# Eight graph batches, two adjacency layers: the work written out batch by batch, with the variance on GpSimd and the lower fp16 part and the output on VectorE

**Profile.** The page is one execution under the profiler, slowest core; times in us unless marked ns, Lnnn a source line. Parts: engine busy times, 40 slices in busy tenths (PEclk is TensorE's granted clock), DMA queues, the critical chain, the costliest instruction groups (busy, mean ns, idle before and its releaser), DMA issues.

```text
span 181.2 us, 4823 instructions
## 1 busy us (share of the span) xinstructions
PE 136.4 (75%) x1588; PEld 83.9 (46%) x1588; DVE 145.4 (80%) x673; ACT 89.4 (49%) x248; POOL 84.3 (47%) x75
## 2 busy tenths in 40 slices
PE   0111920799799998699889689969979995998980
PEld 0101710664377356534764247624763575354440
DVE  0788798869899999999873989998999986815433
ACT  3500151493493549445860758354944494047232
POOL 3080066068446942693168445684369316240500
PEclk9999999999975699879876996996975999699996
DMA  4799999981995269936993489648472000200023
GB/s 139 294 420 419 421 417 417 423 353 49 380 418 228 119 242 414 383 128 244 402 399 122 154 324 367 263 140 376 148 315 116 0 2 0 116 0 0 35 84 116
DMA packets 8005, 42.51 MB, mean 235 GB/s; under 512 B 1297, under 2 KB 1681, under 8 KB 3889
## 3 DMA queue, kind: packets, MB, share of 16 engines
q1 hardware_dynamic: 6048, 37.88, 52.5%
q10 hardware_dynamic: 1872, 4.27, 6.0%
q0 software_dynamic: 64, 0.13, 0.2%
HBM read 38.08 MB, written 4.19 MB: 233 GB/s over the span
## 4 chain that ended last, share of the span: by engine, by line
DVE 63%; issue 14%; PE 14%; ACT 4%; DMA 2%; DVEq 1%; ACTq 0%
DVE prod_sb L413 17%; DVE st_sb L396 13%; DVE x_sb L476 10%; PE GT L785 8%; DVE gv_sb L454 4%; DVE px_sb L497 3%; DVE gv_sb L458 3%; DMA x_sb<-x 2%; PE Y L798 2%; ACT h_sb L594 2%; PE HS L756 1%; DVE sm_sb L399 1%; PE R L739 1%; PE Q L739 1%; DVE df_sb L400 1%
## 5 line engine op out<-in xcount | busy, mean ns | idle before, releaser
L785 PE MATMUL GT<-adj_sb,hi_sb 128*128 128x512 bf16 x128 | 56.9, 445 | 0.2 <-DVE lo_sb L506 0.2
L785 PE MATMUL GT<-adj_sb,lo_sb 128*128 128x512 bf16 x128 | 56.3, 440 | 0.0
L316 POOL TENSOR_TENSOR out_sb<-px_sb,pos_sb 128x512 f32<-128x512 f32 x14 | 18.3, 1306 | 36.9 <-DVE px_sb L497 31.1
L396 DVE BATCH_NORM_STATS2 st_sb<-x_sb 128x6 f32<-128x128 f32 x128 | 26.3, 278 | 6.0 <-issue 3.6
L413 DVE SCALAR_TENSOR_TENSOR prod_sb<-r_sb,wa_sb 128x128 f32<-128x128 f32 x128 | 30.6, 303 | 0.2 <-issue 0.2
L594 ACT ACTIVATE h_sb<-x_sb,nb_sb,rs_sb 128x128 f32<-128x128 f32 x64 | 26.2, 480 | 1.6 <-POOL nb_sb L307 1.6
L577 ACT ACTIVATE r_sb<-x_sb,nm_sb 128x128 f32<-128x128 f32 x64 | 19.5, 387 | 10.5 <-DVE nm_sb L402 8.0
L798 PE MATMUL Y<-w1t_sb,gt_sb 128*128 128x128 f32 x128 | 19.7, 302 | 4.8 <-ACT gt_sb L608 4.8
L305 POOL TENSOR_TENSOR rs_sb<-v_sb,half_sb 128x8 f32<-128x8 f32 x8 | 13.2, 1648 | 21.6 <-DVE v_sb L490 21.6
L785 PEld LDWEIGHTS GT<-adj_sb,hi_sb 128*128 128x128 f16 x128 | 14.0, 109 | 19.8 <-issue 8.6
L785 PEld LDWEIGHTS GT<-adj_sb,lo_sb 128*128 128x128 f16 x128 | 13.8, 108 | 19.1 <-issue 8.1
(11 more groups left out here) (70 smaller groups left out, 161.8 us busy)
## 6 DMA issues: line engine op xcount, KB each, us to landing
adj_sb<-adj SPq DMA_DIRECT2D x32, 1024.0 KB, 7.0
x_sb<-x SPq DMA_DIRECT2D x8, 512.0 KB, 8.9
out<-out_sb ACTq DMA_DIRECT2D x7, 512.0 KB, 2.7
out<-out_sb ACTq DMA_DIRECT2D x2, 256.0 KB, 2.0
w0t_sb<-w0t ACTq DMA_DIRECT2D x1, 64.0 KB, 4.0
bw_sb<-bias_w SPq DMA_DIRECT2D x1, 64.0 KB, 5.3
w_sb<-w POOLq DMA_DIRECT2D x1, 64.0 KB, 5.6
b_sb<-bias SPq DMA_DIRECT2D x1, 64.0 KB, 6.0
```

The source lines that it names most:

```text
L316: nc.gpsimd.tensor_tensor(out_sb[t.slot][:, blocks, :], px_sb[:, blocks, :], pos_sb[:, blocks, :], ALU.add).then_inc(out_ready, 1)
L396: ins = nc.vector.bn_stats(st[:, u, :], src[:, u, :])
L785: ins = mm(GT[:, h, :], part[t.slot][:, c, :], adj_hi[t.slot][:, HT * h:HT * (h + 1), c, :], start=(c == 0 and part is hi_sb), stop=(c == ...
```

**Starting point.**

| what | value |
|---|---|
| the profiled execution's own time (the span, first to last instruction) | 181.2 us |
| median of the runs | 184.89 us |
| busy: PE, DVE, ACT, POOL | 136.4, 145.4, 89.4, 84.3 us |
| chain that ended last: DVE, issue, PE | 63%, 14%, 14% of the span |
| chain, first `prod` of a step, three steps in a row | starts at 46.72, 65.85 and 84.77 us |
| chain, last `g_sb` of the first layer | 151.51 us |
| 16 `GT` matmuls of the last batch in the chain | 3.79 us |
| mean granted TensorE clock | 0.888 of full speed |
| bytes moved | 42.51 MB, mean 235 GB/s |

**Computes.**

```python
h = jnp.maximum(_layernorm(x), 0.0)
XW = h @ W0
s_j = XW @ a[0, :f];  s_i = XW @ a[0, f:]
den = jnp.exp(s_i[:, :, None] + s_j[:, None, :] + bias_a)
num = A @ den
att = jnp.where(num != 0, den / num, 0.0)
x = x + A @ (att @ XW) + bias_W
h = jnp.maximum(_layernorm(x), 0.0)
g = A @ (h @ W1.T) + bias1
x = x + jnp.where(g >= 0, g, prelu_a * g)
```

**Change tried.** The kernel is rewritten. The hardware loop is gone: every batch is written out, and semaphores are counted from zero. The second normalisation works in halves of four blocks (attention sum, statistics, variance, normalise). Sums of the statistics, variance and the inverse root go to GpSimd for both layers, as do the two differences that split `e` and the set-up of the bias. `lo` moves from GpSimd to VectorE. The final sum moves from GpSimd to VectorE too, as one instruction that takes the positive branch straight from PSUM, so ScalarE's `pos` copy is gone. The bias sum `xb` stays on GpSimd, in two halves. The spread of the column sum is a matmul with a broadcast column in place of a copied 128x128 tile. Ring sizes differ by buffer, and the order of the work on each engine is new. The diff, cut to its core; the first two functions taken out and the three put in after them are GpSimd's (`nc.gpsimd`, `pool`), the rest is VectorE's (`dve`):

```diff
-            def finish(t, half):
-                nc.gpsimd.tensor_tensor(out_sb[t.slot][:, blocks, :], px_sb[:, blocks, :], pos_sb[:, blocks, :],
-                                        ALU.add).then_inc(out_ready, 1)
-            def lower_part(t, half):
-                nc.gpsimd.tensor_tensor(lo_sb[t.slot][:, blocks, :], h2_sb[:, blocks, :], hi_sb[t.slot][:, blocks, :],
-                                        ALU.subtract).then_inc(lo_ready, 1)
+            def variance1(b):   
+                pool.wait_ge(st1_ready, b + 1)
+                tt(df, st[:, :, 1], st[:, :, 4], ALU.subtract).then_inc(v1_step, 1)
+                tt(ss, st[:, :, 2], st[:, :, 5], ALU.add).then_inc(v1_step, 1)
...
+                tt(rs1_sb[s][:], v, root_sb[:], ALU.pow).then_inc(rs1_ready, 1)
+            def variance2(b, h):
+                pool.wait_ge(st2_ready, 2 * b + h + 1)
+                tt(df, st[:, :, 1], st[:, :, 4], ALU.subtract).then_inc(v2_step, 1)
...
+                tt(rs2_sb[s][:, t], v, root_sb[:, t], ALU.pow).then_inc(v2_step, 1)
+                pool.wait_ge(v2_step, n + 8)
+                tt(nb2_sb[s][:, t], nm, rs2_sb[s][:, t], ALU.mult).then_inc(nb2_ready, 1)
+            def add_bias(b, h): 
+                tt(xb_sb[b % RING][:, half(h), :], x_sb[b % X_RING][:, half(h), :],
+                   bw_sb[:].unsqueeze(1).broadcast_to((P, HT, F)), ALU.add).then_inc(xb_ready, 1)
-                tt(sm, st[:, :, 1:3], st[:, :, 4:6], ALU.add).then_inc(step_sem, 1)
-                tt(df, st[:, :, 1], st[:, :, 4], ALU.subtract).then_inc(step_sem, 1)
-                dve.wait_ge(step_sem, t.count(per, 2))
-                ts(nm, sm[:, :, 0], -0.5, None, ALU.mult).then_inc(nm_ready, 1)
+                stt(nm1_sb[s][:], st[:, :, 1], -1.0, st[:, :, 4], ALU.mult, ALU.subtract).then_inc(nm1_ready, 1)
+            def lower_part(b, h):
+                dve.wait_ge(hi_ready, 2 * b + h + 1)
+                tt(lo_sb[s][:, half(h), :], h2_sb[:, half(h), :], hi_sb[s][:, half(h), :], ALU.subtract).then_inc(lo_ready, 1)
+            def finish(b, h):
+                stt(px_sb[:, half(h), :], neg_sb[:, half(h), :], nal_sb[:], x1_sb[b % X1_RING][:, half(h), :],
+                    ALU.mult, ALU.add).then_inc(px_ready, 1)
+                dve.wait_ge(px_ready, 2 * b + h + 1)
+                stt(out_sb[s][:, half(h), :], y[:, half(h), :], 0.0, px_sb[:, half(h), :], ALU.max, ALU.add).then_inc(out_ready, 1)
```

The order on VectorE (first part) and on TensorE (second part) from the third step on (`t` counts batches):

```diff
+                at(stats1, t + 2)
+                at(g_parts, t)
+                at(lower_part, t - 1, 0)
+                at(row_exponents, t + 1)
+                at(dots, t + 1, 1)
+                at(column_exponents, t + 1)
+                at(add_attention, t, 0)
+                at(lower_part, t - 1, 1)
+                at(column_weights, t + 1)
+                at(stats2, t, 0)
+                at(add_attention, t, 1)
+                at(dots, t + 2, 0)
+                at(stats2, t, 1)
+                at(finish, t - 2, 0)
+                at(finish, t - 2, 1)
...
+                at(row_sums, t)
+                at(spread_projection, t)
+                at(project, t - 2, 0)
+                at(project, t - 2, 1)
+                at(weighted, t)
+                at(product, t - 1, 0, range(0, HT))
+                at(product, t - 1, 1, range(0, HT))
+                at(column_sums, t + 1)
+                at(product, t - 1, 0, range(HT, T))
+                at(product, t - 1, 1, range(HT, T))
+                at(turn_sum, t + 1)
```

More of the change, by code:

```diff
@@ L30, with since @@
 P = 128
-SLOTS = 3
 CHUNKS = 4
 PARTS = 3
-H_SCALE = 4096.0
+ADJ_RING, X_RING, X1_RING, RING = 3, 3, 4, 2
+H_SCALE = 2.0 ** 15
 EPS = 1e-5
+ROOT = float(P) ** 0.5
 PROJ = 16 * 2
-CONSTS = 16 * 2
 LATE = 16 * 2
 WEIGHTS = 16 * 2
[L43 to L63, removed]
+def since(eng, signal, count):
+    if count > 0:
+        eng.wait_ge(signal, count)
 def build(nc, x, adj, w0, w0t, a, bias_a, bias_w, w1t, bias1, alpha, out):
@@ L70, in build, with at, half @@
     UC = T // CHUNKS
-    assert B == 8 and F == P and HT * F == 512
+    assert F == P and HT * F == 512
     x_d = x.rearrange("b (p t) f -> b p (t f)", t=T)
     out_d = out.rearrange("b (p t) f -> b p (t f)", t=T)
+    def at(op, b, *args):
+        if 0 <= b < B:
+            op(b, *args)
+    def half(h):
+        return slice(HT * h, HT * (h + 1))
     with ExitStack() as ctx:
@@ L112, in build @@
[L112 to L116, removed]
+        x_sb = ring("x_sb", X_RING, [P, T, F])
+        xb_sb = ring("xb_sb", RING, [P, T, F])
+        r1_sb = ring("r1_sb", X_RING, [P, T, F])
+        x1_sb = ring("x1_sb", X1_RING, [P, T, F])
+        hi_sb = ring("hi_sb", RING, [P, T, F], F16)
+        lo_sb = ring("lo_sb", RING, [P, T, F], F16)
+        out_sb = ring("out_sb", RING, [P, T, F])
@@ new lines, in build @@
+        h2_sb = sb("h2_sb", [P, T, F])
+        neg_sb = sb("neg_sb", [P, T, F])
+        px_sb = sb("px_sb", [P, T, F])
+        gt_sb = sb("gt_sb", [P, T * P])
+        prod_sb = sb("prod_sb", [P, T, F])
+        st1_sb = ring("st1_sb", X_RING, [P, T, 6])
+        st2_sb = ring("st2_sb", RING, [P, T, 6])
+        nm1_sb = ring("nm1_sb", X_RING, [P, T])
+        rs1_sb = ring("rs1_sb", X_RING, [P, T])
+        rs2_sb = ring("rs2_sb", RING, [P, T])
+        nb2_sb = ring("nb2_sb", RING, [P, T])
@@ L139, in build @@
+        ej_sb = sb("ej_sb", [P, T])
         dots_sb = sb("dots_sb", [P, 2, T])
@@ L238, in build @@
[L238 to L245, removed]
+        x_in = [sem(f"x_in{s}") for s in range(X_RING)]
+        adj_in = [[sem(f"adj_in{s}_{c}") for c in range(CHUNKS)] for s in range(ADJ_RING)]
+        out_stored = [sem(f"out_stored{s}") for s in range(RING)]
+        zero_ready, warmed, pick_step, pick_ready = sem("zero_ready"), sem("warmed"), sem("pick_step"), sem("pick_ready")
@@ L267, in step, with load_x @@
[L267 to L272, removed]
+            def load_x(b):
+                since(sp, r1_ready, 2 * (b - X_RING) + 2)
+                since(sp, xb_ready, 2 * (b - X_RING) + 2)
+                sp.dma_start(x_sb[b % X_RING][:].rearrange("p t f -> p (t f)"), x_d[b]).then_inc(x_in[b % X_RING], 16)
@@ L273, in _ @@
+            load_x(0)
+            load_adj(0)
+            sp.dma_start(bw_sb[:], bias_w.unsqueeze(0).broadcast_to((P, F))).then_inc(bw_in, 16)
             sp.dma_start(b1_sb[:], bias1.unsqueeze(0).broadcast_to((P, F))).then_inc(late_in, 16)
-            load_adj(Batch(0, 0), into_used=False)
-            load_x(Batch(0, 1), into_used=False)
-            load_adj(Batch(0, 1), into_used=False)
-            looped(sp, step)
+            for b in range(1, B):
+                load_x(b)
+                load_adj(b)
@@ new lines, in variance2 @@
+            def variance2(b, h):
+                s, n = b % RING, 8 * (2 * b + h)
+                st, t = st2_sb[s][:, half(h), :], half(h)
+                sm = sm2_sb[:, t, :]
+                df, sq, se, v, nm, ss = (dv2_sb[:, i, t] for i in range(6))
+                pool.wait_ge(st2_ready, 2 * b + h + 1)
+                tt(df, st[:, :, 1], st[:, :, 4], ALU.subtract).then_inc(v2_step, 1)
+                tt(sm, st[:, :, 1:3], st[:, :, 4:6], ALU.add).then_inc(v2_step, 1)
+                pool.wait_ge(v2_step, n + 1)
+                tt(sq, df, df, ALU.mult).then_inc(v2_step, 1)
+                pool.wait_ge(v2_step, n + 2)
+                ts(ss, sm[:, :, 1], shrink, 1.0, ALU.mult, ALU.mult).then_inc(v2_step, 1)
+                ts(nm, sm[:, :, 0], -0.5, 1.0, ALU.mult, ALU.mult).then_inc(v2_step, 1)
+                pool.wait_ge(v2_step, n + 3)
+                ts(se, sq, P / 4.0 * shrink, P * EPS * shrink, ALU.mult, ALU.add).then_inc(v2_step, 1)
+                pool.wait_ge(v2_step, n + 6)
+                tt(v, se, ss, ALU.add).then_inc(v2_step, 1)
+                pool.wait_ge(v2_step, n + 7)
+                tt(rs2_sb[s][:, t], v, root_sb[:, t], ALU.pow).then_inc(v2_step, 1)
+                pool.wait_ge(v2_step, n + 8)
+                tt(nb2_sb[s][:, t], nm, rs2_sb[s][:, t], ALU.mult).then_inc(nb2_ready, 1)
@@ new lines, in set_up_bias @@
+            def set_up_bias():
+                copy = nc.gpsimd.tensor_copy
+                pool.wait_ge(late_in, LATE)
+                copy(b1h_sb[:, 0, :], b1_sb[:]).then_inc(bias_step, 1)
+                pool.wait_ge(bias_step, 1)
+                tt(b1r_sb[:, 0, :], b1_sb[:], b1h_sb[:, 0, :], ALU.subtract).then_inc(bias_step, 1)
+                pool.wait_ge(bias_step, 2)
+                copy(b1h_sb[:, 1, :], b1r_sb[:, 0, :]).then_inc(bias_step, 1)
+                pool.wait_ge(bias_step, 3)
+                tt(b1r_sb[:, 1, :], b1r_sb[:, 0, :], b1h_sb[:, 1, :], ALU.subtract).then_inc(bias_step, 1)
+                pool.wait_ge(bias_step, 4)
+                pool.wait_ge(ones_ready, 2)
+                for i, part in enumerate((b1h_sb[0:1, 0, :], b1h_sb[32:33, 1, :], b1r_sb[64:65, 1, :])):
```

(241 more changed lines are left out.)

632 lines of the change are left out of this document (158 added, 474 removed).

**Forecast.** VectorE was taken to bound the six middle steps at 16.8 us, TensorE close behind at about 15.3, so 17.2 each; 184.9 - 10.2 (steps) - 3.6 (loop turn) = 171 us, 163 to 179 eight times in ten.

**After the run.** Slower: a run takes 17.5% more time than it did.

The changed kernel takes 216.89 us (median of four runs, 214.21 to 217.14); the kernel before took 184.57 us beside it. The ratio is 1.1745, with a 95% interval of 1.1636 to 1.1854: 32 us slower, where 14 us faster was forecast. The profiled execution's span is 214.7 us.

What follows compares the result with a forecast made beforehand.

Steps and rivals of the forecast that it cites:

- The way to the slower side that the prediction named: Middle steps: small GpSimd instructions collide with VectorE, delay `lo`, lower TensorE's clock; step 19.5 us, total about 186; slower 0.09.
- Start and tail I leave as they are: Before and after the six middle steps: the time there was taken as unchanged, no gain or loss counted.
- The middle step: Six middle steps: VectorE's part falls from 18.9 to 16.8 us; 17.2 taken for bubbles, six times 1.7 saved.
- The moved work: VectorE, each step: gains two `lo` of 0.69 us and two output sums of 0.75 to 0.82, 3.0 us in all.
- The waits beside GpSimd: VectorE's tiny instructions end with large GpSimd ones beside them: about 4.6 us per step, 1 us allowed after the change.
- The loop's turn: Turn of the hardware loop: one idle stretch of 3.6 us, claimed to go with the loop.

**Why the prediction was wrong.**

**The main cause.** The changed kernel took 216.9 us where 171 was forecast, mainly because a load was held: 36.4 us of the 216.9 go when that load alone is issued earlier. The change let the statistics of a batch read its input x three batches ahead of the product, in place of two, and kept the order of the loads: x of a batch is issued behind the adjacency of the batch before. That adjacency load waits until a product has freed its buffer, and x waits with it in SyncE's queue. The statistics stand first in VectorE's step, so VectorE, and TensorE behind it, stood idle until x landed, 12 to 14 us in each of three steps (42.4 us in all with the 2.8 of the first batch). With only these loads of x, from the fourth batch on, issued ahead of the adjacency load of the batch before, the kernel took 180.5 us instead of 216.9, and the three steps 16.4, 14.7 and 17.1 us instead of 27.8, 28.1 and 28.9. Without the held load the rewrite is about 2% faster than the kernel before (ratio 0.979, 0.967 to 0.992). The order of the loads alone is not dear: in the kernel before, with each x put behind the adjacency of its own batch, x came at most 5.7 us late, and one run took 188.4 us beside 184.2.

The Trainium skill says, on the page "DMA: Bandwidth & Descriptors", section "Anatomy of one DMA — SWDGE (gpsimd) path", that a DMA engine does not wait on a semaphore: the wait happens on the issuing sequencer before dispatch. The trace agrees for SyncE's queue, which waited 138.8 us for products in all: x was issued at 84.29 us, directly behind an adjacency load of which the first part was let go at 81.57 and the last at 83.75.

**The step that failed.** The prediction summed a step from the instructions of VectorE, put TensorE close behind, and charged nothing for the loads: it took them to stay ahead as before. What the runs showed in its place is 12 to 14 us of waiting for x in each of three steps. This could have been read in the diff: SyncE still issues the x of a batch behind the adjacency of the batch before, the product in a step now lies three batches behind the statistics, and the number of adjacency buffers stayed at three. The trace of before already showed SyncE waiting 94.4 us for products; there it did no harm, since x was read a step later. The way to the slower side that the prediction named, many small GpSimd instructions that collide with VectorE and delay the lower part, is not what happened. There are 22 more of them per batch (26 against 4, where eighteen were counted), yet VectorE was busy less (129.8 us against 145.4), TensorE waited for the lower part ahead of no product, and its longest waits, 39.9 us in five, were for `g`, which VectorE forms behind the statistics of x.

**"Start and tail I leave as they are" failed too.** The prediction put a change of the start at nothing, without a reason. The weighted sum of the third batch (TensorE's narrow product with `g`, by which a step is timed here) starts at 71.4 us, 15.8 later than before, and this stays with x issued earlier (71.5). Even without the held load, the 180.5 us lie above the forecast's range of 163 to 179. The chain of the changed kernel through this part:

```profile
44.07 1.65 POOL rs_sb L208
45.72 1.26 POOL xb_sb L242
46.98 0.31 POOL b1h_sb L248
...
53.10 1.03 POOL rs_sb L228
...
54.43 1.66 ACT h_sb L477 x4
...
56.77 0.69 DVE lo_sb L388
57.47 2.76 DVE prod_sb L328 x16
...
62.02 1.65 DVE st_sb L319 x8
...
66.60 1.80 DVE prod_sb L328 x7
68.40 1.57 DVE st_sb L319 x8
```

GpSimd does the first variance, half a bias sum, 4.4 us of bias set-up (46.98 to 51.37) and the second variance one behind the other; VectorE stands in its order behind the lower part, which needs the end of that row; and before it splits `g` it takes statistics for two later batches. That last part, two `st_sb` and one set of dot products, some 5 us, is work done ahead and not lost. Two reorderings of the start, both on top of the earlier x, gave 178.35 us (the lower part later in VectorE's order, the bias set up one batch later) and 179.05 (the exponentials of ScalarE earlier as well) against 180.5. They moved the wait to others (7 us for the bias, 8 for a copy of ScalarE), so the reading of the chain is not confirmed by a gain of its size, and what the start's 15.8 us come from stays open.

**The middle step did get shorter, by more than forecast, and VectorE did not bound it.** Forecast was 17.2 us, bound by VectorE at 16.8 with TensorE close behind. With x issued earlier the five steps from the weighted sum of the third batch to that of the eighth average 15.8 us ((150.71 - 71.50) / 5; before, 19.3 with the turn of the loop). TensorE is busy 77.8 of these 81.0 us, at a granted clock of 0.89, which points to it as the limit. VectorE is busy 68.5 us in them, 13.7 per step. Part of that is because only three of the five took statistics of a new batch, the other two having been taken in the start. The moved work was sized well (0.69 us against 0.69 for the lower part, 0.69 against 0.75 to 0.82 for the output). Which of the many moves shortened the step was not tried one by one; the place of the lower part did not, for with it back on GpSimd the steps took 15.9 us.

**The waits beside GpSimd were read rightly; what they were worth is not shown.** The prediction held that a tiny VectorE instruction beside a large GpSimd one ends when that one ends, some 4.6 us a step. The small `nm` (the negative mean) went from a mean of 0.705 us to 0.172, though as another instruction. What is left falls mainly on `px`, which adds the negative branch to the residual and took 1.22 us beside a bias sum in the run with x earlier, where 0.74 is usual:

```profile
111.46 0.74 DVE L398 SCALAR_TENSOR_TENSOR px_sb<-neg_sb,nal_sb,x_sb 128x512 f32<-128x512 f32 x1
...
112.21 2.98 POOL L245 TENSOR_TENSOR xb_sb<-x_sb,bw_sb 128x512 f32<-128x512 f32 x2
...
112.84 1.22 DVE L398 SCALAR_TENSOR_TENSOR px_sb<-neg_sb,nal_sb,x_sb 128x512 f32<-128x512 f32 x1
```

The Trainium skill's "GPSIMD Engine Reference", section "1. Specifications", states that GpSimd shares its SBUF interfaces with VectorE and contends with VectorE instructions that have two SBUF inputs or run in a 2-port mode. `px`, with two tensor inputs, agrees (1.22 us against 0.74). `nm`, with one, was lengthened as well (2.32 us against 0.17); whether it ran in such a mode no run shows. With the lower part back on GpSimd the kernel took 215.3 us with x held and 178.95 with x earlier, against 216.9 and 180.5. That is 1.6 us less each time, within the spread of the runs: no gain from moving it to VectorE shows.

**The loop's turn was counted too high.** The prediction took 3.6 us for the idle stretch at the turn of the loop, and 4.6 us of waits beside GpSimd from every step. The stretch is gone, but it was not worth 3.6 us. In the kernel before, the step across the turn, from the fifth weighted sum (93.54 us) to the sixth (113.97), took 20.4 us, and its neighbours 18.9 and 19.1: 1.4 more. In that step VectorE stood at the turn while GpSimd worked off its bias sum, and `nm` then took no longer than by itself:

```profile
96.58 2.35 POOL L291 TENSOR_TENSOR xb_sb<-x_sb,bw_sb 128x1024 f32<-128x1024 f32 x1
97.71 1.65 DVE L396 BATCH_NORM_STATS2 st_sb<-x_sb 128x6 f32<-128x128 f32 x8 [3.56 <-issue]
...
100.18 0.17 DVE L402 TENSOR_SCALAR nm_sb<-sm_sb 128x8 f32<-128x8 f32 x1
```

The forecast sum so counts about 2.2 us (3.6 - 1.4, an estimate from these steps) twice, little beside the 46 us by which it missed.

**What to carry to other kernels.**

When a rewrite changes how many batches ahead one stage runs, go through the load queue as through an engine: for each load, name the buffer release that the load in front of it waits for, and how long before its first use that comes. A small load that everything needs first should not stand behind a large one that waits for a buffer; here that cost 36.4 us. And a change that rewrites the start should have its start summed instruction by instruction, as the steady step is.

**What the runs showed of the hardware that was not expected.**

TensorE's granted clock made each step in which x was held longer still. In the changed kernel TensorE stood idle for 11.6 us ahead of the weighted sum at 99.18; of the 32 product matmuls behind it, the first sixteen took 5.58 us and the next sixteen 3.73. The busy times of these two stretches (window and its length, then busy us and instructions of PE, PEld, DVE, ACT, POOL, then granted clock, DMA share, GB/s):

```profile
101.05:106.63 5.58, 5.58 (x20) 1.86 (x22) 5.27 (x30) 2.30 (x8) 2.03 (x8) 0.64 0.01 3
107.20:110.90 3.70, 3.70 (x20) 1.71 (x20) 3.67 (x13) 2.46 (x7) 3.54 (x5) 1.00 0.24 49
```

The mean granted clock was 0.64 of full speed in the first, between the levels of 1.2 and 2.4 GHz, and 1.00 in the second. So some 1.9 us of this step (5.58 - 3.73) are not the wait itself but what the lower clock took behind it. In the other two such steps the first sixteen took 5.21 and 6.04 us.

A chain of tiny GpSimd instructions is long for what it does: one half of the second variance, nine instructions on 128x4 to 128x8 elements, took 3.55 us in the changed kernel's start (25.79 to 29.34), of which the inverse root was 1.16 and the others 0.19 to 0.34 each.
